# Graph attention in groups of sixteen pairs: run boundaries from DRAM, one form of one-hot, gathers written out, residual rows kept in DRAM

**Profile.** How to read it: one execution, slowest core, us unless ns; L and a number is a source line. 1 busy time by engine, 2 the same in 40 slices (tenths; PEclk the granted TensorE clock), 3 DMA queues, 4 the chain that set the end, 5 groups by cost and what they waited for, 6 DMA issues and landing times. The chain is left out here.

```text
span 6639.6 us, 107385 instructions
## 1 busy us (share of the span) xinstructions
PE 4697.2 (71%) x24885; PEld 3274.9 (49%) x24886; DVE 3179.3 (48%) x8400; ACT 2733.9 (41%) x7028; POOL 3589.9 (54%) x3906
## 2 busy tenths in 40 slices
PE   3077887867777767777765399994466776766599
PEld 2055555533444333444434399994344444444466
DVE  7444444444444443333334022222678888888711
ACT  6344444434434433334333144442155555554122
POOL 0177777777777777777764400002567777775000
PEclk6577777766666666666665699997666666667599
DMA  1477777766666666666653211113333333332000
GB/s 55 134 195 194 196 196 196 195 178 169 169 171 169 169 166 179 179 179 180 181 160 127 103 36 35 36 35 91 94 86 90 89 89 89 90 87 68 14 19 20
DMA packets 492885, 814.79 MB, mean 123 GB/s; under 512 B 220318, under 2 KB 337431, under 8 KB 492663
## 3 DMA queue, kind: packets, MB, share of 16 engines
q0 software_dynamic: 209424, 640.25, 35.7%
q1 hardware_dynamic: 283366, 173.52, 8.6%
HBM read 712.59 MB, written 100.85 MB: 123 GB/s over the span
## 5 line engine op out<-in xcount | busy, mean ns | idle before, releaser
L943 POOL DMA_INDIRECT rows<-node_limbs,psrc x2496 | 2374.5, 951 | 906.2 <-issue 528.5
L1207 PE MATMUL ps<-rows,hot 128*128 128x257 bf16 x7488 | 1635.0, 368 | 783.7 <-DMA rows<-node_limbs,psrc 624.1
L1002 DVE TENSOR_TENSOR shared<-shared,ps 128x257 f32 x2496 | 1056.2, 423 | 1643.0 <-PE ps L1207 1329.5
L1207 PEld LDWEIGHTS ps<-rows,hot 128*128 128x128 bf16 x7488 | 798.2, 123 | 1560.5 <-DVE shared L1002 731.0
L2070 POOL DMA_INDIRECT rows<-attn_table,idx x832 | 889.5, 1069 | 254.4 <-issue 252.8
L1120 ACT ACTIVATE away<-iota_f,pdl 128x128 f32<-128x128 f32 x2496 | 758.8, 386 | 46.8 <-PE ps L1207 46.8
L2392 PE MATMUL ps<-rows,hot 128*128 128x264 f32 x1664 | 665.9, 554 | 57.3 <-DVE rows L2169 51.2
L2392 PEld LDWEIGHTS ps<-rows,hot 128*128 128x128 f32 x1664 | 430.8, 278 | 159.9 <-issue 66.9
L1886 POOL COPY idx<-slots 128x2 int32 (+1 forms) x49 | 9.5, 194 | 858.3 <-DVEq L1896 799.8
L2190 DVE TENSOR_TENSOR sums<-sums,ps 128x264 f32 x832 | 357.1, 429 | 132.0 <-PE ps L2392 71.2
L1805 PEld LDWEIGHTS ps<-feat 128*128 128x128 f32 x3392 | 398.0, 193 | 6.4 <-DVE feat L1736 1.0
(11 more groups left out here) (444 smaller groups left out, 6427.4 us busy)
## 6 DMA issues: line engine op xcount, KB each, us to landing
rows<-node_limbs,psrc POOLq DMA_INDIRECT x2496, 3.2
feat<-in_edge_attr_dram SPq DMA_DIRECT2D x832, 32.0 KB
node_limbs<-limbs SPq DMA_DIRECT2D x99, 196.0 KB, 3.3
slot_rows<-zeros SPq DMA_DIRECT2D x108, 128.0 KB, 3.2
feat<-slot_rows SPq DMA_DIRECT2D x106, 128.0 KB, 2.0
slot_out<-feat SPq DMA_DIRECT2D x106, 128.0 KB, 1.9
rows<-attn_table,idx POOLq DMA_INDIRECT x832
node_limbs<-limbs SPq DMA_DIRECT2D x12, 784.0 KB, 3.6
```

The source lines that it names most:

```text
L943: g.indirect_dma_start(rows[:, n % RING, :], None, tables[k % 2], bass.IndirectOffsetOnAxis(ap=psrc[:, n:n + 1], axis=0)).then_inc(row_sem ...
L1002: v.tensor_tensor(row, row, ps[banks(k, i)[h * G + b]][:, 0:F + 1], ALU.add).then_inc(added.h, 1)
L1207: mm = pe.matmul(ps[cycle[s]][:, 0:F + 1], hot[:, 2 * half + h, b, :], rows[:, s, m * LIMB:m * LIMB + F + 1], start=(m == 0), stop=(m == 2))
```

**Starting point.**

| what | value |
|---|---|
| median of 3 runs | 6640.32 us (6636.33 to 6643.1) |
| the profiled execution's own time | 6641.72 us |
| its span, first to last instruction | 6639.6 us |
| mean granted TensorE clock | 0.713 of full speed |
| busy: PE, DVE, ACT, POOL | 71%, 48%, 41%, 54% of the span |

**Computes.**

```
def _L1_gnn_ref(feat, edge_attr, src, dst, W_fc, W_e, attn_h, attn_e, attn_t, bias):
    ft = (feat @ W_fc).reshape(N, H, D)                       # N 6250, H 8 heads, D 32
    eh = jnp.einsum('nhd,hd->nh', ft, attn_h)
    et = jnp.einsum('nhd,hd->nh', ft, attn_t)
    ...
    e = jax.nn.leaky_relu(eh[src] + ee + et[dst], negative_slope=NEG_SLOPE)
    e_max = jax.ops.segment_max(e, dst, num_segments=N)
    ...
    ex = jnp.exp(e - e_max[dst])
    denom = jax.ops.segment_sum(ex, dst, num_segments=N)
    a = ex / denom[dst]
    msg = ft[src] * a[:, :, None]
    rst = jax.ops.segment_sum(msg, dst, num_segments=N)
...
x = x + _L1_gnn_ref(_layernorm(x, axis=-1), edge_attr_64, src, dst, ...)
```

**Modification.** In `attend` a group has AG = 16 pairs, so there are 52 groups. Everything that was done once for 8 pairs is done once for 16, on tiles of twice the width; `messages` is still two multiplies, of eight pairs each instead of four. The one-hots are marked, transposed and kept in two halves of eight pairs.

The run boundaries are no longer spread by TensorE and copied by ScalarE. `run_start` is float32 and lives only in the first two stages (in `shared`). In `degrees` SyncE writes it eight times over, once for each head, to `start_table` in DRAM, and in `attend` it loads 128 rows of 128 numbers for each group into `starts`.

The bfloat16 one-hots `hot_b` are gone. Where they were used, the upper halves of the float32 numbers in `hot` are read as bfloat16 (`upper(hot[:])`), so each number lies two elements from the next.

POOL's loop, the copy to `idx` and the dummy are gone: 832 gathers are written out, each takes its indices straight from a column of `psrc`, and before every second one from the 65th on POOL waits until the two pairs 64 before it are summed.

`acc` is written back to `resid` in DRAM in `combine`, in four parts, its place is used by `attend`, and `close_attention` loads it again in seven parts, to each of which it then adds the attention result and the bias. In `feed_forward` `zt` uses the memory of `sums`.

```diff
+AG = 2 * G
+GROUPS = NPAIR // AG
...
-    run_start = sb("run_start", [P, ETB, P], BF16)
+    run_start = shared[:, 0:ETB * P].rearrange("p (b l) -> p b l", l=P)
...
+                    for e in range(HEADS):
+                        sp.dma_start(start_table.rearrange("(b p e) l -> e p b l", p=P, e=HEADS)[e], run_start).then_inc(starts_stored.h, 16)
+                    sp.wait_ge(starts_stored.h, 16 * HEADS)
...
-                    for d, k in node_tiles(sp):
-
-                        sp.wait_ge(ft_ready.h, d + 1)
-                        sp.dma_start(attn_table[bass.ds(d * P, P), :], stage2[:, k, :]).then_inc(ft_out[k].h, 16)
+                    for lo, hi in PARTS:
+                        sp.wait_ge(y_used.h, hi + 2)
+                        sp.dma_start(resid[lo * P:hi * P, :].rearrange("(d p) f -> p d f", p=P), acc[:, lo:hi, :]).then_inc(x_kept.h, 16)
+                        for d, k in node_tiles(sp, lo, hi):
+
+                            sp.wait_ge(ft_ready.h, d + 1)
+                            sp.dma_start(attn_table[bass.ds(d * P, P), :], stage2[:, k, :]).then_inc(ft_out[k].h, 16)
...
-                    with sp.Fori(0, QUADS) as i:
-                        for u in range(4):
-                            sp.wait_ge(terms_used.h, 4 * i + u + 1)
-                            sp.dma_start(edge_terms[:, u].rearrange("p j e -> p (j e)"), ee_table[:, bass.ds((4 * i + u) * G * HEADS, G * HEADS)]).then_inc(edge_terms_in[u].h, 16)
+                    for n in range(GROUPS):
+                        u = n % 4
+                        if n >= 4:
+                            sp.wait_ge(terms_used.h, n - 3)
+                        sp.dma_start(edge_terms[:, u].rearrange("p j e -> p (j e)"), ee_table[:, n * AG * HEADS:(n + 1) * AG * HEADS]).then_inc(edge_terms_in[u].h, 16)
+                        if n >= 2:
+                            sp.wait_ge(scanned.h, n - 1)
+                        sp.dma_start(starts[:, n % 2, :], start_table[n * P:(n + 1) * P, :]).then_inc(starts_in[n % 2].h, 16)
...
-                            g.wait_ge(rows_used.h, q + 1)
-                            g.tensor_copy(idx[:, u, :], psrc[:, bass.ds(q * G, G)]).then_inc(idx_ready.h, 1)
-                            g.wait_ge(idx_ready.h, idx_ready.base + q + 1)
-                            g.tensor_tensor(carrier[:], psrc[:, 0:1], psrc[:, 0:1], ALU.add)
-                            for b in range(G):
-                                g.indirect_dma_start(rows[:, u, b, :], None, attn_table,
-                                                     bass.IndirectOffsetOnAxis(ap=idx[:, u, b:b + 1], axis=0)).then_inc(rows_in[u].h, 16)
+                    for n in range(NPAIR):
+                        u, b = n // AG % 4, n % AG
+                        if n >= 4 * AG and n % 2 == 0:
+                            g.wait_ge(summed.h, n // 2 - 2 * AG + 1)
+                        g.indirect_dma_start(rows[:, u, b, :], None, attn_table,
+                                             bass.IndirectOffsetOnAxis(ap=psrc[:, n:n + 1], axis=0)).then_inc(rows_in[u].h, 16)
...
-                        m = heads(u)[:, 4 * half:4 * half + 4]
+                        m = heads(u)[:, 8 * half:8 * half + 8]
...
-                        add_sums(q, tiles, (1, 2, 3))
+                        add_sums(q, tiles, range(1, 6))
                         node_maxima(n, logits_steps(n + 1, turn_of(q, u, 2), u2) if there(n + 1) else [nothing] * 4)
-                        add_sums(q, tiles, (4, 5))
+                        add_sums(q, tiles, range(6, 10))
                         distances(n, un)
...
-                        add_sums(q, tiles, (6, 7))
+                        add_sums(q, tiles, range(10, AG))
...
-                        a.activation(hot_b[:, u], hot[:, u], ACT.Relu, bias=ones[:, 0:1], scale=-1.0)
-                        a.activation(hot[:, u], hot[:, u], ACT.Relu, bias=ones[:, 0:1], scale=-1.0).then_inc(marked.h, 1)
+                        some = hot[:, u, G * half:G * half + G, :]
+                        a.activation(some, some, ACT.Relu, bias=ones[:, 0:1], scale=-1.0).then_inc(marked.h, 1)
...
-                            mm = pe.transpose(turned_marks[:, b * P:(b + 1) * P], hot_b[:, u, b, :], ident_b[:])
+                            mm = pe.transpose(turned_marks[:, b * P:(b + 1) * P], upper(hot[:])[:, u, G * half + b, :], ident_b[:])
...
-                                           hot_b[:, u, b, :], upper(cand[:])[:, :, b, :], start=True, stop=True)
+                                           upper(hot[:])[:, u, b, :], upper(cand[:])[:, :, b, :], start=True, stop=True)
...
+                    for c in range(7):
+                        sp.dma_start(acc[:, c * SHARE:(c + 1) * SHARE, :],
+                                     resid[c * SHARE * P:(c + 1) * SHARE * P, :].rearrange("(d p) f -> p d f", p=P)).then_inc(x_in[c].h, 16)
...
+                    for c in range(7):
+                        v.wait_ge(x_in[c].h, 16)
+                        part = slice(c * SHARE, (c + 1) * SHARE)
+                        rows = acc[:, part, :].rearrange("p t (h d) -> p t h d", d=HD)
+                        v.tensor_tensor(rows, rows, features[:, part], ALU.add).then_inc(v_step.h, 1)
...
+                        v.tensor_tensor(acc[:, part, :], acc[:, part, :], bias[:].rearrange("p (t f) -> p t f", t=1).to_broadcast([P, SHARE, F]), ALU.add).then_inc(v_step.h, 1)
```

More of the change, by code:

```diff
@@ L2012, in attend @@
             edge_terms_in = [sem(f"edge_terms_in{u}") for u in range(4)]
+            starts_in = [sem(f"starts_in{k}") for k in range(2)]
             terms_used = sem("terms_used")
@@ L2263, in last @@
                         shrink_sums(q, tiles)
-                        add_sums(q, tiles, range(8))
+                        add_sums(q, tiles, range(AG))
                     steps(begin, both, last)(v)
@@ L2319, in begin @@
                         expand_changes(0)
-                        keep_starts(0)
-                        mark(0, 0)
-                        mark(1, 1)
-                        keep_marks(0, 0)
+                        for n in range(2):
+                            for half in range(2):
+                                mark(n, n, half)
+                        for half in range(2):
+                            keep_marks(0, 0, half)
                         chain(0, 0)
@@ L2329, in _ @@
                 def _(pe):
-                    def spread_starts(n):
-                        if not isinstance(n, int) or n > 0:
-                            pe.wait_ge(scanned.h, n)
-                        pe.matmul(ps[0][0:G * HEADS, P:2 * P], spread[:, bass.ds(n % 16, 1), :].rearrange("p a m -> p (a m)"),
-                                  run_start[:, bass.ds(n // 16, 1), :].rearrange("p a m -> p (a m)"), start=True, stop=True).then_inc(starts_spread.h, 1)
                     def turn_logits(n, u):
@@ L2394, in sum_pairs @@
                                 mm.then_inc(summed.h, 1)
-                    def release(q):
-                        pe.wait_ge(summed.h, 4 * q + 4)
-                        pe.sem_inc(rows_used.h, 1)
                     def begin():
-                        pe.wait_ge(patterns_set.h, 1)
-                        spread_starts(0)
-                        turn_marks(0, 0)
+                        for half in range(2):
+                            turn_marks(0, 0, half)
+                        pe.wait_ge(parts_set.h, 1)
                         spread_terms(0, 0)
                         turn_logits(0, 0)
-                        turn_marks(1, 1)
+                        for half in range(2):
+                            turn_marks(1, 1, half)
                         turn_runs(0)
-                        spread_starts(1)
                         spread_terms(1, 1)
@@ L2446, in _build @@
     assert NT % 7 == 0
+    acc = sb("acc", [P, NT, F], F32, bigs)
+    zt = sums[:].rearrange("p t f -> p (t f)")[:, 0:FC * NPAD].rearrange("p (c n) -> p c n", c=FC)
     def close_attention():
@@ L2452, in close_attention @@
             bias = sb("gat_bias", [P, F], F32, ctx)
+            SHARE = NT // 7
+            x_in = [sem(f"x_back{c}") for c in range(7)]
             with nc.Block() as block:
```

239 lines of the change are left out of this document (108 added, 131 removed).

**Forecast.** VectorE was taken to set the pace before, GpSimd's gathers after the change. 6641.7 - 118 (stage) + 9 (other parts) = 6533, and 1.4 less against the median: 6531 us; range 6460 to 6620 at 8 in 10.

**Effect.** Run time went down by 1.7%.

The changed kernel takes 6528.8 us (median of 4 runs, 6525.2 to 6531.2); the kernel before, run beside it, takes 6641.7 us (4 runs, 6636.3 to 6644.2). The ratio is 0.9831, with a 95% interval of 0.9814 to 0.9848. The profiled execution spans 6526.7 us against 6639.6, so 112.9 us less.

| stretch | before, us | after, us | difference |
|---|---|---|---|
| up to the first gather of attention | 4793.2 | 4802.5 | +9.3 |
| of that, `combine` from its first expert row added to that gather | 211.3 | 220.5 | +9.2 |
| first gather to the end of the last add | 1335.8 | 1210.6 | -125.3 |
| from there to the end | 510.6 | 513.6 | +3.0 |

A forecast was written before the change was run, and what follows sets the result against it.

The forecast's parts named there:

- GpSimd, 22.7 us for sixteen pairs: In `attend` after the change: written-out gathers need 20.1 us plus 2.6 held by message multiplies, so gathers set the pace.
- hold: In `attend`, gathers wait for the message multiply in progress: 2.6 us in sixteen pairs, from 2.0 to 3.2.
- The second rival: In `attend`, multiplies do not delay gathers, leaving only VectorE's 20.3 us: stage 1094, time 6407 us; chance 0.08.
- VectorE, 20.3 us: In `attend`, VectorE's need for sixteen pairs after the change: 25.0 less 4.7 us saved, bounds 18.2 to 23.8.
- the four savings: VectorE in `attend`, sixteen pairs: work done once 1.2 us, fixed instruction time 1.9, drains and registers 1.0, sum waits 0.6.
- the sign named for it: In `attend`, VectorE would wait 2 to 3 us a group for rows at `all_terms`, showing the forecast right.
- the first rival: In `attend`, VectorE keeps the pace, needing over 22.7 us for sixteen pairs; at 23.8, time 6585 us; faster, chance 0.19.
- The tail, 42 us: In `attend`, from the end of the last gather to the last adds: 42 us against 33 before.
- The stage, -118: Attention, first gather to end of last add: 1218 us instead of 1336, so 118 us less.
- The write-back, +6: Storing `acc` in `combine`, four times 1.6 MB: 2 us for each of three parts, bounds 0 and 18.
- `close_attention`, +2 and the degrees, +1: Twelve more instructions in `close_attention` without waits for `acc`, +2 us; float32 `run_start` on VectorE in `degrees`, +1 us.
- third rival: In `attend`, TensorE loads one-hots lying two apart slower, adding up to 4.6 us; time 6708; chance slower 0.08; forecast took 0.

**Why the prediction was right, step by step.**

The forecast of 6531 us stands beside 6528.8, and its mechanism was the one at work: the gathers, held by the multiplies, set the pace. That the total is only 2 us off is in part luck, since the stage came out 7 us shorter than forecast and the rest 3 us longer. And the pace passed to the gathers with a far smaller margin than the working had, as VectorE's term below shows.

- **GpSimd, 22.7 us for sixteen pairs.** Measured 22.49 over the groups in steady state: 20.06 and a hold of 2.44 where 2.6 was taken out of 2.0 to 3.2. The rule (a gather waits for the end of the multiply in progress, and ends 0.87 later) held with 0.8 in the rows above, and carried to multiplies of 1.22 and 4.42 us. The multiply of 2048 elements took 2.286 us where 2.28 was worked out. That no gather is held with an input in PSUM is what the Trainium skill, SBUF — State Buffer, Who interferes with whom, states of instructions with at most one SBUF input; the runs agree (1160 ns at most against 3053). Its remark that `tensor_tensor` did not stall such DMAs is not borne out here: the hold is 122 us. The second rival (no hold, 6407 us) is refuted for this kernel.
- **VectorE, 20.3 us.** This step was mis-sized. By estimate VectorE needs 21.5 to 21.75: 22.05 with four multiplies less the 0.30 that they add, or 21.90 with weights in PSUM less the 0.37 of the second exponential. Without the loop it is 20.66, less the same 0.37 is 20.3, so the four savings were sized well in sum; what the working left out is the loop, 1.24 us a group. Hence VectorE waits 41.6 us for rows in 22 places, and not 2.4 us in each of 50 groups; the sign named for it did not come, and comes near (1.8 us, 49 times) only with the loop written out. GpSimd's period is longer by 0.7 to 1.0 us instead of 2.4. By these numbers another microsecond on VectorE would have made the first rival true. The working also takes TensorE's answers as they were; the mean granted clock in `attend` was 0.70 before and 0.80 after (4850 to 5960 us), and what that gave VectorE is not separated.
- **The tail, 42 us.** 45.6 from the end of the last gather (5967.5) to the end of the adds (6013.1).
- **The stage, -118.** -125.3: eleven microseconds less for the gathers (1165.0 instead of 1176: 8 from the hold and 3 from a cadence of 1.254 instead of 1.257), and 3.6 more for the tail.
- **The write-back, +6.** +9.2, within its bounds of 0 and 18, through the transfers named.
- **`close_attention`, +2 and the degrees, +1.** +3.0 from the last add to the end, with no wait for `acc`; the start of the convolutions moved by 0.3.
- **Strided weight loads, 0 (third rival).** The loads from the odd halves of `hot`, grouped by line, 4850 to 5960 us, answering to the earlier trace rows:

```profile
L2334 PEld LDWEIGHTS ps<-ident_b,hot 128*128 128x128 bf16 x792 | 62.4, 111 | 22.3 <-issue 8.1
...
L2357 PEld LDWEIGHTS ps<-cand,hot 128*128 128x128 bf16 x784 | 25.4, 102 | 41.1 <-DVE cand L2127 40.5
```

and the packed form of the second before the change, 4835 to 6095 us:

```profile
L2373 PEld LDWEIGHTS ps<-cand,hot_b 128*128 128x128 bf16 x808 | 28.1, 99 | 15.5 <-DVE cand L2123 15.5
```

111 and 102 ns where the packed forms took 135 and 99, at the lower clock named above; packed loads of `hot_t` in the same stretch after the change take 100 and 115. So no cost is to be seen. This agrees with the Trainium skill, TensorE: Matmul & The Clock Gate, Weight-path perf modes, by which the fast load reads columns packed or strided.

**What to carry to other kernels.**

When two engines run nearly level, price the hold between them with the rows at hand before lengthening an instruction: one multiply of all sixteen pairs was cheaper as an instruction than four and made the kernel 101 us slower, by its hold, by the sums that had to wait for it, or by both, and multiplies with their second input in PSUM held nothing. A saving on an engine that is not the pace (written-out gathers before the change, the loop written out after it) measures as nothing or less and is worth its price once the other limit is gone, so try such edits in pairs. Split a large store that runs beside small urgent transfers; here 49 pieces cost 1 us where four cost 9.

**What the runs showed of the hardware beyond expectation.**

- A loop of 354 VectorE instructions stood 3.05 us and more behind its branch, at each of eleven ends, with two loads of instructions in the gap; in one of 252 the next instruction followed 0.27 us after the branch's start. That the loads are what it waits for is argued from their place, not tried with a shorter body.
- GpSimd's small copies are held by VectorE's multiplies like gathers: 2.25 us instead of 0.20.
- Short VectorE instructions with two inputs in SBUF hold gathers too: the 0.42 us of a rescaling made one take 1.16 us instead of 0.95.
